# Three float32r picks for four groups in place of two bf16 picks in a two-layer graph network

**Profiler page.** How to read it: one execution, slowest core, us unless ns; L and a number is a source line. 1 busy time by engine, 2 the same in 40 slices (tenths; PEclk the granted TensorE clock), 3 DMA queues, 4 the chain that set the end, 5 groups by cost and what they waited for, 6 DMA issues and landing times.

```text
span 5032.9 us, 74554 instructions
## 1 busy us (share of the span) xinstructions
PE 3920.8 (78%) x18993; PEld 2235.7 (44%) x18993; DVE 1620.2 (32%) x5618; ACT 797.9 (16%) x1861; POOL 2773.6 (55%) x2937
## 2 busy tenths in 40 slices
PE   6787887888888878888887777776776777768887
PEld 3444554555555545555553333333333333334444
DVE  2112111211111111122224444444444444444444
ACT  1222222222222222222220000000000000001111
POOL 5555555555555555555545555555555555555554
PEclk7666556556656565666667888888888888888888
DMA  3111111111111111111111111111111111111111
GB/s 62 26 27 26 27 26 27 26 27 26 27 26 26 27 26 26 27 29 29 29 32 27 32 30 32 30 32 30 31 30 30 33 32 30 32 31 33 36 34 34
DMA packets 412533, 151.46 MB, mean 30 GB/s; under 512 B 336837, under 2 KB 412233, under 8 KB 412361
## 3 DMA queue, kind: packets, MB, share of 16 engines
q0 software_dynamic: 93856, 72.27, 8.1%
q1 hardware_dynamic: 316392, 75.92, 7.4%
q10 hardware_dynamic: 2258, 2.98, 0.4%
HBM read 146.10 MB, written 4.80 MB: 30 GB/s over the span
## 4 chain that ended last, share of the span: by engine, by line
PE 55%; another core or an unknown queue 18%; issue 18%; DVE 4%; DVEq 3%; ACT 2%; DMA 0%; ACTq 0%; SPq 0%
PE ps_h L688 16%; PE ps_h L655 11%; PE ps_m L632 8%; PE ps_s L622 8%; PE ps_t L646 6%; PE ps_a L648 3%; DVEq L817 2%; PE ps_nodes L698 2%; DVE edge L812 1%; DVE picked L858 1%; DVE pre L879 1%; ACT w_edge L531 1%; PE ps_t L679 1%; ACT msg L553 0%
## 5 line engine op out<-in xcount | busy, mean ns | idle before, releaser
L424 POOL DMA_INDIRECT edge<-x,idx x1564 | 1476.8, 944 | 1148.2 <-issue 508.8
L424 POOL DMA_INDIRECT edge<-x_dram,idx x1369 | 1296.5, 947 | 1083.8 <-issue 644.3
L688 PE MATMUL ps_h<-acc,at_place 125*128 125x480 bf16 x5880 | 1462.0, 405 | 79.1 <-issue 73.8
L622 PE MATMUL ps_s<-edge,msg 128*48 128x48 f32 x6256 | 548.7, 246 | 806.8 <-issue 458.4
L622 PEld LDWEIGHTS ps_s<-edge,msg 128*48 128x48 f32 x6256 | 445.7, 156 | 1515.3 <-issue 1502.1
L688 PEld LDWEIGHTS ps_h<-acc,at_place 125*128 125x128 bf16 x5880 | 631.6, 110 | 764.7 <-issue 312.0
L655 PE MATMUL ps_h<-edgeT,w_edge 128*128 128x512 f32 x782 | 713.7, 1011 | 152.6 <-ACT w_edge L531 144.2
L632 PE MATMUL ps_m<-w_sb,hT 128*128 128x48 f32 x3128 | 633.4, 365 | 15.5 <-ACT hT L535 9.5
L632 PEld LDWEIGHTS ps_m<-w_sb,hT 128*128 128x128 f32 x3128 | 576.6, 276 | 130.5 <-issue 130.5
L821 DVE TENSOR_TENSOR acc<-acc,ps_s 48x48 f32 x782 | 152.8, 195 | 1479.2 <-remote 723.3
L812 DVE TENSOR_SCALAR edge<-iota_sb,rel 128x48 f32<-128x48 f32 x3128 | 560.9, 249 | 21.7 <-issue 18.0
(11 more groups left out here) (63 smaller groups left out, 961.6 us busy)
## 6 DMA issues: line engine op xcount, KB each, us to landing
e_sb<-e SPq DMA_DIRECT2D x196, 192.0 KB
edge<-e SPq DMA_DIRECT2D x196, 128.0 KB
edge<-x,idx POOLq DMA_INDIRECT x1564
edge<-x_dram,idx POOLq DMA_INDIRECT x1369
idx<-src_tiles SPq DMA_DIRECT2D x392, 4.0 KB
x_win<-xT SPq DMA_DIRECT2D x391, 9.0 KB
acc<-xT ACTq DMA_DIRECT2D x1, 2343.8 KB, 23.0
x_dram<-feats SPq DMA_DIRECT2D x10, 234.4 KB
```

What stands on the lines that cost most here:

```text
L424: pool.indirect_dma_start(out=cols, out_offset=None, in_=rows_of, in_offset=bass.IndirectOffsetOnAxis(ap=index, axis=0)).then_inc(done, 16)
L622: last = nc.tensor.matmul(ps_s[:, :], lhsT=msg[:, v % 2, t, :], rhs=edge[:, v, t, 0:WIN], start=(t == 0), stop=(t == TILES - 1))
L688: last = nc.tensor.matmul(ps_picked[odd], lhsT=at_place[:, odd, c, :], rhs=x1_parts[:, c, part, :], start=(c == 0 and part == 0), stop=(c ...
```

**Starting point.**

| | before |
|---|---|
| median of three runs | 5027.5 us |
| the profiled execution: its own time, its span | 5034.68 us, 5032.9 us |
| busy: TensorE matmul, weight load | 3920.8 us (78%), 2235.7 us (44%) |
| busy: VectorE, ScalarE, GpSimd | 1620.2 us (32%), 797.9 us (16%), 2773.6 us (55%) |
| chain of waits that ended last: TensorE, unknown releaser, issue, VectorE | 55%, 18%, 18%, 4% |
| TensorE's granted clock, 200 to 2200 us (layer 0), 2400 to 4800 us (layer 1) | 0.61, 0.84 of full speed |
| one ReLU of layer 1 on ScalarE, mean (363 ns by the page's groups) | 0.363 us |

**Computes.**

```python
def L0(x, src, dst, e32):
    h = relu(concat([x[dst], x[src], e32]) @ W1 + b1)      # 128 -> 128
    return segment_sum(h @ W2 + b2, dst, 12500)            # 128 -> 48
def L1(x, src, dst, e48):
    return (1 + eps) * x + segment_sum(relu(x[src] + e48), dst, 12500)
x1  = layernorm(x  + L0(x,  src, dst, edge_attr_32))
out = layernorm(x1 + L1(x1, src, dst, edge_attr_48))
```

**Patch.** x1 is kept as two float32r parts in place of three bf16 ones, in a buffer of its own. A pick is then 20 matmuls, and three of the four groups of an iteration have their last tile picked. The 60 matmuls of an iteration's three picks are dealt out over the four groups in shares of 8, 7, 8 and 7 chunks (two matmuls each). One accumulator serves both layers, and is cleared by chunks when layer 0 is done with them; the source numbers of the picked tiles come from the whole table of them.

```diff
-PARTS = 3
+PARTS = 2
+PICKS = 3
-SHARES = (range(0, CHUNKS // 2), range(CHUNKS // 2, CHUNKS))
+UNITS = [(m, c) for m in range(PICKS) for c in range(CHUNKS)]
+SHARES = (UNITS[0:8], UNITS[8:15], UNITS[15:23], UNITS[23:30])
...
-        at_place = sb("at_place", [NP, 2, CHUNKS, P], BF16)
+        at_place = sb("at_place", [NP, PICKS, CHUNKS, P], F32R)
+        x1_parts = sb("x1_parts", [NP, CHUNKS, PARTS, CB * D], F32R)
-        acc = [sb("acc0", [P, ACCW]), sb("acc1", [P, ACCW])]
+        acc = sb("acc", [P, ACCW])
...
         def gathered(S, u):
-            return TILES - 1 if S is S1 and u % 2 else TILES
+            return TILES - 1 if S is S1 and u < PICKS else TILES
+        FIRST_SPREAD = ((0, 0), (0, 1), (0, 2), (1, 0), (1, 1))
+        def spread_in(i, u):
+            return ((i + 1, 2), (i + 2, 0), (i + 2, 1))[u]
...
             def steps1(i, c):                      # ScalarE
-                    if u % 2 == 0 and not last_iteration(i):
-                        place_column(i * 2 + (u // 2 + 3), (u // 2 + 1) % 2)
+                    if u < PICKS and not last_iteration(i):
+                        place_column(*spread_in(i, u))
...
             def steps1(i, c):                      # TensorE, after sum_messages(S1, i, u, 0)
                     if not last_iteration(i):
-                        if u % 2 == 0:
-                            place_row(i * 2 + (u // 2 + 3), (u // 2 + 1) % 2)
-                        pick_rows(i * 2 + (u // 2 + 2), u // 2, SHARES[u % 2])
+                        if u < PICKS:
+                            place_row(*spread_in(i, u))
+                        pick_rows(i + 1, SHARES[u])
...
+            def pick_rows(j, units):
+                for m, c in units:
+                    if c == 0:
+                        pe.wait_ge(S1["places"], j * PICKS + (m + 1))
                     for part in range(PARTS):
+                        last = nc.tensor.matmul(ps_picked[m], lhsT=at_place[:, m, c, :], rhs=x1_parts[:, c, part, :],
                                                 start=(c == 0 and part == 0), stop=(c == CHUNKS - 1 and part == PARTS - 1))
+                    if c == CHUNKS - 1:
+                        last.then_inc(S1["ten"], 1)
...
+            def zero_sums(read, c, pieces=1):      # VectorE, ten times in layer 0
+                dve.wait_ge(read, c * pieces + pieces)
+                nc.vector.tensor_copy(by_chunk(acc)[:, bass.ds(c, 1), :], zeros[:, :].unsqueeze(1).to_broadcast([D, 1, CN])).then_inc(S0["zeroed"], 1)
             def steps0(i, c):
-                nc.vector.tensor_copy(acc[1][0:D, bass.ds(i * P, P)], zeros[:, :])
...
             def steps1(i, c):                      # VectorE, after onehot(S1, i, u, ahead=1)
-                    if u % 2 == 0 and u + 1 in groups_of(i):
-                        select_rows(i * 2 + u // 2, u // 2, u + 1)
-                    if u % 2 and not last_iteration(i):
-                        find_places(i * 2 + (u // 2 + 3), (u // 2 + 1) % 2)
+                    if u == 0:
+                        select_rows(i, 2)
+                    elif not last_iteration(i):
+                        if u >= 2:
+                            select_rows(i + 1, u - 2)
+                        find_places(*spread_in(i, u - 1))
...
             def split(c):
                 nc.vector.tensor_scalar(part[0], x1, 0.0, None, ALU.add).then_inc(done, 1)
-                nc.vector.tensor_tensor(rest, x1, part[0], ALU.subtract).then_inc(done, 1)
-                nc.vector.tensor_scalar(part[1], rest, 0.0, None, ALU.add).then_inc(done, 1)
-                nc.vector.tensor_tensor(part[2], rest, part[1], ALU.subtract).then_inc(done, 1)
+                nc.vector.tensor_tensor(part[1], x1, part[0].bitcast(F32), ALU.subtract).then_inc(done, 1)
```

More of the change, by code:

```diff
@@ L33 @@
 F32 = mybir.dt.float32
-BF16 = mybir.dt.bfloat16
+F32R = mybir.dt.float32r
 I32 = mybir.dt.int32
@@ L70 @@
 NORM_EPS = 1e-5
-SHARES = (range(0, CHUNKS // 2), range(CHUNKS // 2, CHUNKS))
+UNITS = [(m, c) for m in range(PICKS) for c in range(CHUNKS)]
+SHARES = (UNITS[0:8], UNITS[8:15], UNITS[15:23], UNITS[23:30])
 ROUND = 1.5 * 2 ** 23
 assert CHUNKS * NP * CB == N and NP <= P and ACCW >= N and ITERS <= P and CB * D <= GE and WIN + D + DE == P
-assert UNROLL * GE + SLOTS * TILES + TROWS // P * D <= ACCW
+assert TROWS // P * D <= ACCW and UNROLL * GE + SLOTS * TILES <= PIECES * HB * D
 def build(nc, x, xT, src_tiles, dst_tiles, dst_groups, e32, e48, w1, w2, b1, b2, eps, ident, iota, center, normed,
@@ L107, in build @@
         root_eps = sb("root_eps", [P, 1])
-        zeros = sb("zeros", [D, P])
+        zeros = sb("zeros", [D, 1])
         ones = sb("ones", [ITERS, P])
@@ L133, in build @@
         places_sb = sb("places_sb", [NP, CHUNKS])
-        at_place = sb("at_place", [NP, 2, CHUNKS, P], BF16)
[L135 to L138, removed]
-        picked = sb("picked", [P, D, CB])
-        split_rest = sb("split_rest", [NP, 1, HB * D])
-        acc = [sb("acc0", [P, ACCW]), sb("acc1", [P, ACCW])]
[L144 to L149, removed]
+        at_place = sb("at_place", [NP, PICKS, CHUNKS, P], F32R)
+        col_place = sb("col_place", [P, SLOTS + UNROLL])
+        col_rest = sb("col_rest", [P, SLOTS])
+        place_col = sb("place_col", [P, PICKS])
+        picked = sb("picked", [P, D, CB])
+        x1_parts = sb("x1_parts", [NP, CHUNKS, PARTS, CB * D], F32R)
+        acc = sb("acc", [P, ACCW])
+        zero_table = acc[:, 0:TROWS // P * D]
+        dst_t = sb("dst_t", [P, SLOTS * TILES], I32)[:, :]
         staged = sb("staged", [D, CN])
         feats = sb("feats", [NP, PIECES, HB * D])
-        resid = sb("resid", [NP, PIECES, HB * D])
+        resid_sb = sb("resid_sb", [P, PIECES * HB * D])
+        resid = resid_sb[0:NP, :].rearrange("p (c n) -> p c n", c=PIECES)
+        dst_g = resid_sb[0:ITERS, 0:UNROLL * GE].bitcast(I32)
+        src_all = resid_sb[:, UNROLL * GE:UNROLL * GE + SLOTS * TILES].bitcast(U32)
         square = sb("square", [NP, 2, HB * D])
@@ L173, in build @@
         ps_h = [pb(f"ps_h{k}", [H, GE]) for k in range(2)]
-        ps_a = pb("ps_a", [WIN, H])
+        ps_awin = pb("ps_a", [P, H])
+        ps_a = ps_awin[0:WIN, :]
         ps_m = pb("ps_m", [P, TILES, D])
@@ L177, in build @@
         ps_nodes = pb("ps_nodes", [P, GE])
-        ps_picked = [ps[:, 0:CB * D] for ps in ps_h]
-        ps_place = [ps_t[1][0:NP, 0:P], ps_m[0:NP, :, :].rearrange("p t f -> p (t f)")[:, 0:P]]
+        ps_picked = [ps[:, 0:CB * D] for ps in (*ps_h, ps_t[0])]
+        ps_place = [ps_t[1][0:NP, 0:P], ps_m[0:NP, :, :].rearrange("p t f -> p (t f)")[:, 0:P], ps_awin[0:NP, 0:P]]
         ps_row, ps_merged = ps_t[1][:, 0:P], ps_h[1][:, 0:D]
@@ L210, in layer_sems @@
             counts = ("onehot", "awin", "stat", "trans", "edgeT", "pre", "h", "msgp", "sum", "msg", "seg", "acc",
-                      "parts", "column", "row", "places", "ten", "picked", "staged", "nodes",
+                      "parts", "zeroed", "column", "row", "places", "ten", "picked", "staged", "nodes",
                       "resid", "square", "var", "std", "rstd", "norm")
@@ L488, in _ @@
             for dst, src in ((iota_sb[:, :], iota), (w1_dst[:, :], w1[0:D, :]), (w2_sb[:, :], w2), (b1_sb[:, :], b1),
-                             (places_sb[:, :], places), (src_col[:, :], src_columns),
+                             (places_sb[:, :], places), (src_all, src_tiles),
                              (b2_sb[:, :], b2.to_broadcast([P, D])), (res_scale[:, :], eps.to_broadcast([P, 1])),
@@ L495, in _ @@
                 act.dma_start(w_edge[D:P, u, :], w1[D:P, :]).then_inc(s_const, 16)
-            act.dma_start(acc[0][0:D, 0:N], xT).then_inc(s_xT, 16)
+            act.dma_start(acc[0:D, 0:N], xT).then_inc(s_xT, 16)
             act.wait_ge(s_const, 16 * N_CONST)
@@ L514, in norm_steps_after @@
                     act.wait_ge(S["acc"], i * UNROLL)
-                    nc.scalar.activation(staged[:, :].unsqueeze(1), by_chunk(acc[n])[:, bass.ds(c[0], 1), :],
+                    nc.scalar.activation(staged[:, :].unsqueeze(1), by_chunk(acc)[:, bass.ds(c[0], 1), :],
                                          ACT.Copy).then_inc(S["staged"], 1)
@@ L536, in steps0, with place_column @@
                     norm_steps_after(0, S0, i, c, u)
[L538 to L542, removed]
+            def place_column(j, m):
+                if not isinstance(j, int) or j >= 1:
+                    act.wait_ge(S1["row"], j * PICKS + (m - PICKS + 1))
+                nc.scalar.activation(place_col[:, m:m + 1], col_place[:, bass.ds(j * UNROLL + m, 1)], ACT.Copy).then_inc(S1["column"], 1)
             def steps1(i, c):
                 for u in groups_of(i):
-                    if u % 2 == 0 and not last_iteration(i):
-                        place_column(i * 2 + (u // 2 + 3), (u // 2 + 1) % 2)
+                    if u < PICKS and not last_iteration(i):
+                        place_column(*spread_in(i, u))
                     if c is not None and u == 3:
```

(115 more changed lines are left out.)

**Forecast.** Layer 1 was taken as bound by GpSimd's gathers and by TensorE, VectorE and ScalarE handing groups round. 2.4 us exposed less 1.38 us saved, 1.0 us x 98 = 100 us on 5027 us, gave 5130 us, range 4920 to 5420.

**Effect.** The kernel now needs 12.0% more time.

The changed kernel takes 5620.55 us (median of ten runs, 5610.14 to 5647.26) against 5022.48 us before, measured side by side: a ratio of 1.1199 (95% interval 1.1173 to 1.1225), 12.0% slower. The profiled execution took 5623.71 us, its span is 5621.9 us.

What follows compares the result with a forecast made beforehand.

Steps and rivals of the forecast that it cites:

- the new selections expose 4.5 to 6.8 us of TensorE's time: Layer 1, groups 0, 2 and 3: selections from picks just finished or still running leave TensorE waiting 4.5 to 6.8 us an iteration.
- the waits already there would swallow over half of that: Layer 1: existing waits absorb over half of the exposed time, 2.4 us an iteration stay, net 1.0 us after the gather.
- the picks cost what they did: TensorE in layer 1: still 60 pick matmuls an iteration, each float32r one taken at the 246 ns of bf16.
- one gather less an iteration saves 1.38 us: GpSimd in layer 1: one gather fewer an iteration, 1.38 us each, at most 135 us over 98 iterations.

**Why the direction was right and the size wrong.**

The change made the kernel 12.0% slower (5620.55 us against 5022.48 us), and the main cause is where the selections stand in VectorE's order. A selection that reads a pick still in the making holds up the add behind it, and that add holds up TensorE's next segment sum, so the two engines wait for each other in turn. Moving the selections alone to the group that uses them, with the same instructions, took the kernel to 5072.71 us, 1.0096 of before; moving two comparisons too took it to 4931.06 us, 0.9808 of before. The forecast was 5130 us, 4920 to 5420. What follows is told by an iteration (four groups of 512 edges) of layer 1, from 2800 to 4400 us of each profile.

- **Forecast: the new selections expose 4.5 to 6.8 us of TensorE's time, in three of the four groups.** The mechanism was right and named the right groups. After the change TensorE waits ahead of the segment sum in these three groups alone, on average 2.9, 4.8 and 2.5 us, 10.2 us in all. The forecast had 2.4 us for the first, by its own sums 0.3 to 1.8 us for the second and 1.8 to 2.6 us for the third. Only the second is far off: there TensorE's signal that the pick was done came late (told last below).
- **Forecast: the waits already there would swallow over half of that, so 2.4 us stay, and 1.0 us after the saved gather.** This is the step that failed. The iteration grew by 30.6 - 24.0 = 6.6 us. With the selections alone moved it took 24.2 us, so that 6.4 us stayed of their exposure (5.8 us by the whole of layer 1, (3008 - 2439)/98) where the forecast had 2.4. Two parts make it up. TensorE's idle time ahead of the segment sum was 10.2 us with the selections early and 6.0 us with them late: old idle time of about that size was taken up, over half as forecast, but of a larger sum, and 4.2 us stayed. And the 60 pick matmuls took 297 ns each in place of 264, 2.0 us that the forecast put at nothing.
- **Forecast: the picks cost what they did, 60 at 246 ns.** This failed too: they took 297 ns each, 3.0 us more an iteration (927.9/52.25 against 986.9/66.75). Moving the selections, with float32r kept, gives 264 ns and takes 2.0 us of it back; bf16 operands in the changed order give 270 ns, 1.6 us back, and the kernel took 5519.89 us, 101 us less of the 598 lost. The two parts overlap. By the traces 33% of the pick matmuls of the changed kernel start while the granted clock is at half (1.2 GHz), 16% in the kernel before, 15% with the selections moved, and 28% with bf16 operands. So the order of the selections doubled that share; that the pauses it made are what lowered the clock was not tried by itself.
- **Forecast: one gather less an iteration saves 1.38 us.** Not in this order of work. GpSimd's wait for VectorE's add rose from 312.9/66.75 = 4.7 to 455.5/52.25 = 8.7 us an iteration. Only with selections and comparisons moved, when that wait was 3.4 us, was the kernel faster than before, by 96 us (5027.72 - 4931.06), and that the saved gather is what made it so is not shown.
- **The sum again, by TensorE's time an iteration:** 4.1 us more idle ahead of the segment sum (10.2 against 6.1 before), 3.0 us more in the picks, 0.3 us more in the sums themselves (142.5/52.25 against 160.0/66.75), about 0.5 us for a third row of block numbers, less 0.7 us that picks waited before (47.7/66.75): 7.2 us, against 6.6 measured, as the parts overlap a little. 98 x 6.6 = 647 us, against 631 us that layer 1 grew by.
- **VectorE's idle time was room in one order and not in the other.** Before, VectorE was idle for 13.4 us an iteration. Its work rose from 10.6 us to 13.6 in the changed kernel, and its idle time rose as well, to 17.0 us; with the selections moved, and 13.7 us of work, it was 10.5 us, and 9.3 us with the comparisons moved too.

**Left open: TensorE's signals come late, before and after the change.** In the second group the selection started at 4108.99 us, while the record of the matmul that ends its pick ends at 4105.74 us. The trace's own semaphore events have that signal at 4108.77 us, so the selection did wait for TensorE; over all iterations it started 2.9 us after that recorded end, in the other two groups 0.13 and 0.15 us after theirs. The kernel before has such waits already, and they are most of what its VectorE waited for: ahead of comparisons and accumulations 706 of 899 us have no releaser in the profile (10.6 us an iteration), although by the program both wait only for TensorE and for earlier work of VectorE itself. For one of them:
```profile
3608.78 0.56 PE L622 MATMUL ps_s<-edge,msg 128*48 128x48 f32 x8
...
3619.00 0.20 DVE L821 TENSOR_TENSOR acc<-acc,ps_s 48x48 f32 x1 [8.65 <-remote]
```
The recorded end of this sum is 3609.34 us, and its signal came at 3618.81 us. Why these signals are late no run shows.

**What to carry to other kernels.**

When two engines hand work to and fro, an operation that waits for the other engine should stand as late in its own in-order queue as its result allows, and read what was finished a turn earlier; here that needed no further instruction and was worth 548 us. Idle time of an engine is not by itself room for new work: the same 3 us of new work on VectorE lengthened the iteration by 6.6 us in one order and by 0.3 us in another. Before counting on idle time, follow the wait to what releases it, and see whether the new work delays that. An engine's saved work (here one of 14 gathers) need not show in the time while that engine waits for another. And a wait can cost more than its own length: here 4.2 us of new idle time on TensorE came with 2.0 us of longer matmuls, and both went when the selections were moved.

**What the runs showed of the hardware.**

A float32r matmul of 480 columns is nearly as cheap as a bf16 one. At the full granted clock (2.4 GHz) 16 of them took 3.70 us, 231 ns each, where 15 bf16 ones of the kernel before took 3.23 us, 215 ns. In the traces from 2800 to 4400 us the starts of two successive pick matmuls lie 217 ns apart in float32r and 203 ns in bf16 (medians) at the full clock, and 400 ns in both at half of it (1.2 GHz). Its weight loads are dearer. From 4000 to 5000 us, the kernel after and then the same kernel with bf16 operands:
```profile
L693 PEld LDWEIGHTS ps_h<-x_parts,at_place 125*128 125x128 f32 x1310 | 282.8, 223 | 42.6
```
```profile
L693 PEld LDWEIGHTS ps_h<-x_parts,at_place 125*128 125x128 bf16 x1383 | 172.0, 124 | 193.5 <-issue 108.8
```
That is 223 ns against 124 ns for 128 columns, still less than the 297 ns that a pick matmul takes in the changed kernel. The Trainium skill, page "TensorE: Matmul & The Clock Gate", section "Weight-path perf modes — Fast Weight Load (FWL) and DoubleRow", says that the fast load is on for a full 128 columns of weights in a type other than FP32, and does not say on which side float32r falls; these two rows agree with float32r not having it.

TensorE's recorded ends can't be taken as the moment at which a result is there. The Trainium skill, page "Perfetto Trace Analysis", section "Summary: the profiler window per engine type", says that the profiler estimates the end of a TensorE instruction and hides the true one. This trace agrees: at a recorded full clock the signal of a pick came at 4108.77 us, 3.0 us after the recorded end of the matmul that gives it, and in the kernel before a segment sum's came 9.5 us after (3618.81 against 3609.34 us). Whether the matmul or only its signal was late no run here shows. In the page's rows such a wait stands as `remote`.
